# The experts' keys are split into fp16 parts by ScalarE and VectorE, without GpSimd

## The edit

GpSimd no longer touches the keys. ScalarE makes the high part of the keys and of the values straight from the staged fp32 weights, with the power of two as the scale of its activation. VectorE makes the low part of the keys in one pass (staged times scale, minus high). For the values GpSimd still scales in place, now after ScalarE has read them, and subtracts. A buffer is loaded again after the low keys and the low values of its last chunk. The lists of stages of all five engines are new; two excerpts are shown, and the rest of the diff in full.

```diff
@@ ORDER, GpSimd (first and last lines) @@
     pool="""
-        clear:0.0 rstd:0.0 selectors:0.0 clear:1.0 rstd:1.0,2.0,3.0 scale:0.0 bias:0.0 square:0.0 bias:1.0 clear:2.0 scale:0.1 bias:2.0 split_low:0.0 zero:4.0
-        square:1.0,2.0 rstd:4.0,4.1 bias:3.0,4.0 scale_wq:1.0 scale:1.0 zero:5.0 rstd:5.0 square:3.0 rstd:5.1 scale:1.1,2.0 split_low:0.1 scale:2.1 rstd:6.0
+        clear:0.0 rstd:0.0,1.0,2.0 clear:1.0 rstd:3.0 bias:0.0 square:0.0 bias:1.0 clear:2.0 square:1.0 selectors:0.0 scale:0.1 rstd:4.0,4.1 zero:4.0
+        bias:2.0,3.0 square:2.0 scale_wq:1.0 zero:5.0 rstd:5.0,5.1 scale:1.1 scale_wq:2.0 values_low:0.0 bias:4.0,5.0 square:3.0 rstd:6.0,6.1 values_low:1.0
...
@@ ORDER, VectorE (the stretch with the last chunks of the keys before and during the experts) @@
-        copy_pT:9.3 source:8.0 low:10.0 heads:9.0 norm:11.1 update:9.0 norm:11.2 source:9.0 expert_low:8.0 norm:11.3 expert_low:9.0 choose:8.0,9.0 hid_low:0.0
-        low:11.0 max:10.0 hid_low:1.0 added:0.0,0.1 hid_low:2.0 added:1.0,1.1 hid_low:3.0 added:2.0,2.1 max:10.1 hid_low:4.0 added:3.0,3.1 hid_low:5.0
+        heads:8.0 keys_low:8.0 max:9.2 keys_low:9.0 max:9.3 update:8.0 copy_pT:9.1,9.2 inverses:9.0 source:8.0 copy_pT:9.3 low:10.0 heads:9.0 norm:11.2
+        update:9.0 expert_low:8.0 source:9.0 norm:11.3 choose:8.0 expert_low:9.0 keys_low:10.0 hid_low:0.0 choose:9.0 low:11.0 hid_low:1.0 added:0.0
+        keys_low:11.0 added:0.1 hid_low:2.0 added:1.0 max:10.0 added:1.1 hid_low:3.0 added:2.0 max:10.1 added:2.1 hid_low:4.0 added:3.0 keys_low:12.0
...
@@ -387,7 +386,7 @@
         pT_done, pT_copied_act, pT_copied_dve, heads_done = sem("pT_done"), sem("pT_copied_act"), sem("pT_copied_dve"), sem("heads_done")
         inv_ready, inv_T_done, inv_T_copied, yT_ready = sem("inv_ready"), sem("inv_T_done"), sem("inv_T_copied"), sem("yT_ready")
         o_done, x_updated, src_final = sem("o_done"), sem("x_updated"), sem("experts_input_ready")
-        staged, weights_scaled, hi_split, lo_split = sems("weights_staged", STAGES), sem("weights_scaled"), sem("weights_hi"), sem("weights_lo")
+        staged, weights_scaled, hi_split, keys_split, values_split = sems("weights_staged", STAGES), sem("weights_scaled"), sem("weights_hi"), sem("keys_lo_split"), sem("values_lo_split")
         x2T_done, x2T_copied, x_hi, x_split, logits_done, exp_done, gates_ready = sem("x2T_done"), sem("x2T_copied"), sem("x2T_hi"), sem("x2T_split"), sem("logits_done"), sem("exp_done"), sem("gates_ready")
         h_done, h_hi, h_ready, y_done, y_added = sem("h_done"), sem("h_hi"), sem("h_ready"), sem("y_done"), sem("y_added")
         res_stored = sem("result_stored")
@@ -426,7 +425,8 @@
 
                 def stage_weights(c):
 
-                    wait(sp, lo_split, 2 * (c - STAGES + 1))
+                    wait(sp, keys_split, c - STAGES + 1)
+                    wait(sp, values_split, c - STAGES + 1)
                     if c == STAGES - 1:
                         sp.wait_ge(decayed_done, B)
                     for k in range(KT):
@@ -522,19 +522,18 @@
                     bias = m[f"{LAYERS[kind(n)]}_bo"]
                     nc.gpsimd.tensor_tensor(x[:, batch(n)], x[:, batch(n)], bias, ALU.add).then_inc(bias_added, 1)
 
-                def scale_chunk(c, part):
+                def scale_values(c):
 
                     i = c % STAGES
-                    pool.wait_ge(staged[i], 16 * (KT + 1) * (c // STAGES + 1))
-                    w, power = (vst[i].rearrange("p c d -> p (c d)"), m["val_scale"]) if part else (kst[i].rearrange("p k c h -> p (k c h)"), m["key_scale"])
-                    nc.gpsimd.tensor_tensor(w, w, power[:].to_broadcast([P, CHUNK * D]), ALU.mult).then_inc(weights_scaled, 1)
-
-                def split_low(c, part):
+                    pool.wait_ge(hi_split, 2 * c + 2)
+                    w = vst[i].rearrange("p c d -> p (c d)")
+                    nc.gpsimd.tensor_tensor(w, w, m["val_scale"][:].to_broadcast([P, CHUNK * D]), ALU.mult).then_inc(weights_scaled, 1)
+
+                def values_low(c):
 
                     es, i = slice(c * CHUNK, (c + 1) * CHUNK), c % STAGES
-                    pool.wait_ge(hi_split, 2 * c + part + 1)
-                    lo, scaled_w, hi = (vals[1][:, es], vst[i][:], vals[0][:, es]) if part else (keys[1][:, :, es], kst[i][:], keys[0][:, :, es])
-                    nc.gpsimd.tensor_tensor(lo, scaled_w, hi, ALU.subtract).then_inc(lo_split, 1)
+                    pool.wait_ge(weights_scaled, c + 1)
+                    nc.gpsimd.tensor_tensor(vals[1][:, es], vst[i][:], vals[0][:, es], ALU.subtract).then_inc(values_split, 1)
 
                 def clear(what):
 
@@ -576,7 +575,7 @@
                     nc.gpsimd.tensor_scalar(wq, wq, QK_SCALE[later], None, ALU.mult).then_inc(wq_scaled[later], 1)
 
                 stage = dict(clear=lambda what, u: clear(what), selectors=lambda n, u: set_selectors(), rstd=lambda n, i: invert(i, n), bias=lambda n, u: add_bias(n), zero=lambda n, u: zero(n), square=lambda b, u: square(b),
-                             scale_wq=lambda layer, u: scale_wq(layer), scale=scale_chunk, split_low=split_low)
+                             scale_wq=lambda layer, u: scale_wq(layer), scale=lambda c, u: scale_values(c), values_low=lambda c, u: values_low(c))
                 for name, n, u in order["pool"]:
                     stage[name](n, u)
 
@@ -775,7 +774,7 @@
 
                 def hidden(q):
                     group, c = q // CHUNKS, q % CHUNKS
-                    pe.wait_ge(lo_split, 2 * c + 1)
+                    pe.wait_ge(keys_split, c + 1)
                     pe.wait_ge(x_split, (group + 1) * GB)
 
                     user = last_in_bank(hidden_bank, q)
@@ -795,7 +794,7 @@
                     e = CHUNK * (q % CHUNKS) + j
                     bank, user = output_bank(q, j), last_in_bank(output_bank, q, j)
                     pe.wait_ge(h_ready, q + 1)
-                    pe.wait_ge(lo_split, 2 * (q % CHUNKS) + 2)
+                    pe.wait_ge(values_split, q % CHUNKS + 1)
 
                     if user >= 0:
                         pe.wait_ge(y_added, GB * (CHUNK * user + j + 1))
@@ -923,13 +922,13 @@
                 def split_high(c, part):
 
                     es, i = slice(c * CHUNK, (c + 1) * CHUNK), c % STAGES
-                    act.wait_ge(weights_scaled, 2 * c + part + 1)
+                    act.wait_ge(staged[i], 16 * (KT + 1) * (c // STAGES + 1))
                     if part and (c + 1) * CHUNK > E // 2:
                         act.wait_ge(scores_done, unit_index(step(CROSS, B - 1) + 1, 0))
                     if not part and (c + 1) * CHUNK > E - 2 * GROUPS:
                         act.wait_ge(scores_done, unit_index(step(RAGGED, B - 1) + 1, 0))
                     hi, w = (vals[0][:, es], vst[i][:]) if part else (keys[0][:, :, es], kst[i][:])
-                    nc.scalar.activation(hi, w, ACT.Copy).then_inc(hi_split, 1)
+                    nc.scalar.activation(hi, w, ACT.Copy, scale=VAL_SCALE if part else KEY_SCALE).then_inc(hi_split, 1)
 
                 def expert_input_T(n):
                     b = batch(n)
@@ -1066,6 +1065,12 @@
                                 ins = nc.vector.scalar_tensor_tensor(lo, ps[:, t, :], bias[:, t:t + 1], hi, ALU.add, ALU.subtract)
                     ins.then_inc(qk_split, 1)
 
+                def keys_low(c):
+
+                    es, i = slice(c * CHUNK, (c + 1) * CHUNK), c % STAGES
+                    dve.wait_ge(hi_split, 2 * c + 1)
+                    nc.vector.scalar_tensor_tensor(keys[1][:, :, es], kst[i][:], KEY_SCALE, keys[0][:, :, es], ALU.mult, ALU.subtract).then_inc(keys_split, 1)
+
                 def maxima(n, u):
                     k = unit_index(n, u)
                     dve.wait_ge(scores_done, k + 1)
@@ -1159,7 +1164,7 @@
                         else:
                             nc.vector.scalar_tensor_tensor(acc[:, b], part, own, x[:, b], ALU.mult, ALU.add).then_inc(y_added, 1)
 
-                stage = dict(scale_queries=lambda n, u: scale_queries(), constants=lambda n, u: constants(), norm=norms, low=lambda n, u: low_parts(n), copy_v=lambda n, u: copy_v(n), max=maxima, copy_pT=copy_pT, inverses=lambda n, u: inverses(n),
+                stage = dict(scale_queries=lambda n, u: scale_queries(), constants=lambda n, u: constants(), norm=norms, low=lambda n, u: low_parts(n), copy_v=lambda n, u: copy_v(n), keys_low=lambda c, u: keys_low(c), max=maxima, copy_pT=copy_pT, inverses=lambda n, u: inverses(n),
                              heads=lambda n, u: norm_heads(n), update=lambda n, u: update(n), source=lambda n, u: update_end(n), pos_low=lambda n, u: position_low(),
                              expert_low=lambda n, u: input_low(batch(n)), choose=lambda n, u: choose(batch(n)),
                              hid_low=lambda q, u: hidden_low(q), added=add_outputs)
```

More of the change, by code:

```diff
@@ L143 @@
     sp="""
[L144 to L147, removed]
@@ L148 @@
```

(83 more changed lines are left out.)

35 lines of the change are left out of this document (removed).

## What the kernel has to compute

```python
x = x + tanh(g_xattn[0]) * cross_attention(layernorm(x), ctx)        # 16 heads
x = x + tanh(g_ffn[0])   * ragged_attention(layernorm(x))            # 8 heads
x = x + tanh(g_xattn[1]) * decayed_sums(layernorm(x), ctx, ctx)
x = x + tanh(g_ffn[1])   * forward(layernorm(x))                     # as follows, E=32, ES=128, K=4

def forward(src):
    src = src + relative_attention(layernorm(src))                   # 16 heads
    x2 = layernorm(src)
    sel = sigmoid(x2 @ sel_w)
    scores, idx = top_k(sel, K)
    gate = (one_hot(idx, E) * scores[..., None]).sum(-2)
    h = relu(einsum('bsd,edh->bseh', x2, keys))
    moe_out = einsum('bseh,ehd,bse->bsd', h, values, gate)
    return src + moe_out
```

## Where the time went without the edit

| | us |
|---|---|
| median of 3 runs | 275.91 (270.41 to 290.48) |
| profiled execution | 270.4 |
| its span, slowest core | 268.5 |
| TensorE busy | 233.9 (87%) |
| VectorE busy | 212.1 (79%) |
| ScalarE busy | 160.2 (60%) |
| GpSimd busy | 113.7 (42%) |

### Profiler output for the unedited kernel

The page is one execution under the profiler, slowest core; times in us unless marked ns, Lnnn a source line. Parts: engine busy times, 40 slices in busy tenths (PEclk is TensorE's granted clock), DMA queues, the critical chain, the costliest instruction groups (busy, mean ns, idle before and its releaser), DMA issues.

```text
span 268.5 us, 6287 instructions; the slowest of 8 cores (261.8 to 268.5 us)
## 1 busy us (share of the span) xinstructions
PE 233.9 (87%) x1977; PEld 177.7 (66%) x1977; DVE 212.1 (79%) x661; ACT 160.2 (60%) x559; POOL 113.7 (42%) x165
## 2 busy tenths in 40 slices
PE   2966899898897598996986879999999989999994
PEld 1854665576585374763663558877778779888882
DVE  5346678899889758579879797878898998987996
ACT  1026978878776647999995756778747162221210
POOL 6520385775868848318375951581003520000000
PEclk9979999999999779999799889999999999999999
DMA  5712835402553664667762447856440001000001
GB/s 121 260 43 57 226 122 184 130 6 54 150 155 90 182 161 156 187 203 234 205 197 79 124 133 150 214 161 162 115 124 0 2 0 43 0 2 2 1 2 40
DMA packets 37152, 30.08 MB, mean 112 GB/s; under 512 B 2944, under 2 KB 35968, under 8 KB 36992
## 3 DMA queue, kind: packets, MB, share of 16 engines
q1 hardware_dynamic: 36688, 29.60, 38.9%
q10 hardware_dynamic: 432, 0.08, 0.1%
HBM read 19.18 MB, written 9.44 MB: 107 GB/s over the span
## 4 chain that ended last, share of the span: by engine, by line
PE 61%; DVE 17%; ACT 9%; issue 8%; DMA 2%; POOL 1%; SPq 1%; DVEq 0%; ACTq 0%
PE bank L789 15%; PE bank L810 14%; PE bank L618 6%; PE bank L716 5%; PE bank L645 4%; PE bank L727 3%; PE bank L707 3%; PE bank L742 3%; DVE qk_parts L1066 3%; PE bank L690 3%; ACT probs L896 2%; DMA vals_lo<-qk_parts 2%; ACT probs L894 2%; DVE t L1158 2%; PE bank L679 2%
## 5 line engine op out<-in xcount | busy, mean ns | idle before, releaser
L1158 DVE SCALAR_TENSOR_TENSOR t<-bank,gate,t 128x256 f32<-128x256 f32 x124 | 52.1, 477 | 1.4 <-PE bank L810 0.7
L810 PE MATMUL bank<-vals_hi,ctxT 128*128 128x256 f16 x256 | 49.1, 273 | 0.1
L952 ACT ACTIVATE ctxT<-bank 128x512 f16<-128x512 f32 x32 | 19.1, 596 | 45.5 <-PE bank L810 23.2
L896 ACT ACTIVATE probs<-bank,neg_max 128x128 f32<-128x128 f32 x96 | 33.9, 368 | 8.9 <-DVE neg_max L1081 7.4
L810 PE MATMUL bank<-vals_lo,ctxT 128*128 128x256 f16 x128 | 34.9, 273 | 0.0
L507 POOL TENSOR_TENSOR var<-mean_var,eps 128x1 f32<-128x1 f32 x28 | 6.6, 237 | 65.8 <-DVE mean_var L989 65.6
L1145 DVE SCALAR_TENSOR_TENSOR ctxT<-bank,ctxT 128x512 f16<-128x512 f32 x32 | 22.0, 688 | 9.2 <-ACT ctxT L952 9.1
L810 PEld LDWEIGHTS bank<-vals_hi,ctxT 128*128 128x128 f16 x256 | 25.1, 98 | 4.9 <-issue 1.4
L716 PE MATMUL bank<-shape_constants,probs 128*128 128x128 f32 x160 | 25.8, 287 | 2.3 <-ACT probs L894 1.3
L789 PE MATMUL bank<-x2T_hi,keys_hi 128*128 128x256 f16 x128 | 24.9, 277 | 1.8 <-DVE ctxT L1145 1.2
L894 ACT ACTIVATE probs<-rel_shifted,neg_max 128x128 f32<-128x128 f32 x64 | 24.7, 392 | 0.8 <-PE bank L716 0.6
(11 more groups left out here) (152 smaller groups left out, 548.8 us busy)
## 6 DMA issues: line engine op xcount, KB each, us to landing
...
```

The lines of the kernel that those rows point to most:

```text
L810: ins = nc.tensor.matmul(banks[bank][:, t * D:(t + 1) * D], hT[q % 2][hp][:, j * width + t * P:j * width + (t + 1) * P], vals[vp][:, e, :] ...
L896: ins = nc.scalar.activation(pr[:, k % 2, i, :], banks[score_bank(k)][:, i * S:(i + 1) * S], ACT.Exp, bias=nmax[:, k % 2, i:i + 1], accum_ ...
L952: nc.scalar.activation(hT[q % 2][0], banks[hidden_bank(q)][:], ACT.Relu).then_inc(h_hi, 1)
L1158: nc.vector.scalar_tensor_tensor(acc[:, b], part, own, acc[:, b], ALU.mult, ALU.add).then_inc(y_added, 1)
```

## Timing with the edit

The kernel now needs 3.8% less time.

The changed kernel took 260.82 us (median of 4 runs, 260.17 to 262.46). The runs of the kernel before went from 270.41 to 290.48 us, some of them disturbed; every time given here is the median of all runs of a kernel, and every ratio to the kernel before leaves the disturbed runs out. The ratio is 0.9615, with a 95% interval of 0.9513 to 0.9716, which is about 10 us less. The forecast of 269.4 us had the direction and not the size, and its range ended at 263 us.

The account below looks back on a forecast made before the run. The end was taken as set by TensorE from 217 us, and by VectorE's norms and their waits from 125 to 150 us. Sum: 270.4 - 3 (norms) + 2 + 1 (new passes) - 1 (order) = 269.4 us, range 263 to 276 us.

Parts of the forecast that it names:

- Where the end is set: TensorE from 217 us; from 125 to 150 us no engine is full and the end moves with VectorE's norms and waits.
- VectorE's norms get shorter: Norms wait for GpSimd's SBUF passes; half the passes remain, so 4 to 5 us back, about 3 us on the path.
- GpSimd's own work is hardly on the path: Key scalings and subtractions removed from GpSimd, 35.7 us in all, hardly on the path themselves but lengthening VectorE's norms.
- The new passes cost 2 + 1 us: 16 added VectorE passes, 11 us: ten before 150 us cost some 2 us, six in 150 to 217 us about 1 us.
- The new order is worth 1 us by itself: New stage order, maybe a microsecond or two in either direction; given 1 us of gain.
- The way to a slower kernel: VectorE's new passes wait for GpSimd's values work, 1.2 us each; 7 us reach the path, 276 us; slower by over 2%: 0.16.

## Review

### Why the prediction had the direction and missed the size

The forecast was 269.4 us, 1.0 us less than the profiled execution of before; measured were 260.82 us, a ratio of 0.9615 (0.9513 to 0.9716), below the range of 263 to 276 us. A change within 2% had the chance of 0.60, and the gain of over 2% that came had 0.24.

**The main cause.** GpSimd no longer makes 32 passes over the keys, and the five lists are laid for that. With 32 idle passes of the same size put back into the changed kernel it took 268.69 us, 7.9 us more, which is most of the gain of some 10 us. Put back as 64 small instructions over a single column, that take as much of GpSimd's time and beside which VectorE's norms keep their shortest time, they gave 263.82 us: by these medians about 3 us come from GpSimd's time and about 5 us from passes that hold up VectorE. The sum is clear of noise, the split is not. It takes both halves of the change: the new code under the old lists gave a ratio of 1.0085, the old code under the new lists 0.9942.

- **Where the end is set: held.** The attention steps were named as the place where the end moves with VectorE's norms, and there 6.6 of the microseconds were gained (the experts' first matmul starts at 146.4 instead of 153.0 us). From there to the end it was 112.7 instead of 115.5 us.
- **VectorE's norms get shorter, 4 to 5 us back, about 3 us of it on the path: right in kind, half in size.** The 28 instructions that apply the norms fell from 22.7 to 13.8 us in all, 8.9 us. The loss was about as guessed: eight of them lost 4.3 us against the shortest time of their group (some 5 were forecast), the other twenty 6.8 us. I had taken half of it as staying, because half of the passes stay. But a norm is lengthened by a pass that has just begun when it starts. A pass over 128x512 had begun within 0.26 us before 12 of the 28 norms in the kernel before, before 5 with the new code under the old lists, where the sum was 18.2 us, and before 1 in the changed kernel. GpSimd's list alone doesn't tell this, as a pass stands directly behind a deviation 19 times before, and 11 times in the old list without the keys and in the new one alike. The routers' small instructions were held up too (the difference of two 128x32 tiles took 650 ns before, 208 ns after), and VectorE's other work shrank by 15.0 us in all. The term of the sum was 3 us for all that the passes over the keys cost; put back, they cost 7.9 us. So this term was mis-sized by about 5 us. How much of it is the norms' alone no run measured.
- **GpSimd's own work is hardly on the path: doubtful.** It had no term in the sum. With its time taken up by one-column instructions the changed kernel took about 3 us more by the medians, not clear of noise. VectorE waited 5.6 us for the deviations there and 2.3 us in the changed kernel, and SyncE's queue 21.9 and 16.7 us for the low values.
- **The new passes cost 2 + 1 us: right for the old lists only.** They took 11.9 us where 11 us were forecast. With each cut to two columns the old lists gained about 3 us (a ratio of 0.9962 instead of 1.0085) and the new ones nothing that can be measured (260.82 to 260.47 us), though a clearing that these kernels need may hide a microsecond or two.
- **The new order is worth 1 us by itself: right as stated, wrong as a term of a sum.** Alone it gave 0.6%, or 1.6 us. But code and order aren't two terms that add. 1.0085 times 0.9942 is 1.0027, and both together gave 0.9615. I should have asked what the new order does with a GpSimd that has 34 us less to do. By these ratios it is the step that cost most: some 4%, or 11 us, come only where both are there. This isn't to be added to the 5 us above, which were measured under the new lists alone: both say that the passes cost more there than the sum had for them.
- **The way to a slower kernel: did not happen.** The new passes seldom met one of GpSimd's: the low keys took 0.70 us (12 passes) and 0.88 us (4 passes) a piece, not 1.2 us. The 276 us were also too high for their own premise: with 7 us in place of the 3 us for the passes the sum is 273.4 us.

What stays open is why the old lists can't use the relief. The norm instructions were 4.5 us shorter there and the end didn't move. In the traces TensorE's waits for the norms' results up to 150 us go with the lists and not with the code: 5.9 us before and 5.8 us with the new code alone, 1.5 us with the new lists alone and 1.8 us with both. So shorter norms weren't shorter waits under the old lists; what else held TensorE there wasn't tested. Also, how much of the order's part is in which list wasn't found: GpSimd's old list alone, put into the changed kernel, gave 272.29 us, with a wait that it made itself, 7.6 us of TensorE for the placement of keys behind SyncE's reloads. The extra stages in the runs with mixed lists were placed by hand, and better places might move them.
